# Residual stage of the first layer: rings of eight tiles, stores issued by SP five tiles behind the loads

### What is the reference?

```python
x = x + _L0_gnn_ref(_layernorm(x), ...)
x = x + _L0_ffn_ref(_layernorm(x)[None], ...)[0]     # the router needs the mean of _layernorm(x) over all nodes
x = x + _L1_gnn_ref(_layernorm(x), ...)
x = x + _L1_ffn_ref(_layernorm(x)[None], ...)[0]
```

### What was edited?

All rings of `finish0` get LONG = 8 tiles. The stores move from ScalarE to SP, which in each step issues the load of tile t and then the store of tile t-5 once that is normalised; SP also waits for the last stores. ScalarE only normalises. What each wait asks for is the same with eight in the place of four.

```diff
@@ -942,19 +942,22 @@
         def sb(name, shape, dt=F32):
             return ctx.enter_context(nc.sbuf_tensor(name, shape, dt))
 
-        xin = sb("f_xin", [P, DEPTH, D])
-        x1 = sb("f_x1", [P, DEPTH, 2, D])
+        xin = sb("f_xin", [P, LONG, D])
+        x1 = sb("f_x1", [P, LONG, 2, D])
         rd = sb("f_rd", [P, TILES])
-        st = sb("f_st", [P, DEPTH, 6])
-        mv = sb("f_mv", [P, DEPTH, 2])
-        ve = sb("f_ve", [P, DEPTH])
-        rs = sb("f_rs", [P, DEPTH])
-        shift = sb("f_shift", [P, DEPTH])
+        st = sb("f_st", [P, LONG, 6])
+        mv = sb("f_mv", [P, LONG, 2])
+        ve = sb("f_ve", [P, LONG])
+        rs = sb("f_rs", [P, LONG])
+        shift = sb("f_shift", [P, LONG])
         pS = ctx.enter_context(nc.psum_tensor("f_pS", [P, D], F32))
-        m_x = [s.sem(f"f_x{u}") for u in range(DEPTH)]
-        m_st = [s.sem(f"f_st{u}") for u in range(DEPTH)]
+        m_x = [s.sem(f"f_x{u}") for u in range(LONG)]
+        m_st = [s.sem(f"f_st{u}") for u in range(LONG)]
         m_rd, m_x1, m_bn, m_mv, m_var, m_rs, m_shift, m_xn, m_sum = (
             s.sem("f_" + n) for n in ("rd", "res", "bn", "mv", "var", "rs", "shift", "xn", "sum"))
+
+        end = (TILES // LONG, TILES % LONG - 1)
+        LAG = 5
 
         with nc.Block() as block:
             @block.sync
@@ -962,37 +965,43 @@
                 def load(i, u):
                     if not first(i):
 
-                        sp.wait_ge(m_x1, DEPTH * i + u - DEPTH + 1)
-                    sp.dma_start(xin[:, u, :], x[ds((DEPTH * i + u) * P, P), :]).then_inc(m_x[u], 16)
-
-                turns(sp, TILES, DEPTH, load)
+                        sp.wait_ge(m_x1, LONG * i + u - LONG + 1)
+                    sp.dma_start(xin[:, u, :], x[ds((LONG * i + u) * P, P), :]).then_inc(m_x[u], 16)
+
+                def store(i, u):
+                    sp.wait_ge(m_xn, LONG * i + u + 1)
+                    sp.dma_start(s.x1_d[ds((LONG * i + u) * P, P), :], x1[:, u, :, :]).then_inc(m_st[u], 16)
+
+                def step(i, u):
+                    load(i, u)
+                    if u >= LAG:
+                        store(i, u - LAG)
+                    elif not first(i):
+                        store(i - 1, u - LAG + LONG)
+
+                turns(sp, TILES, LONG, step)
+                for n in range(LAG, 0, -1):
+                    store((TILES - n) // LONG, (TILES - n) % LONG)
+                for u in range(LONG):
+                    sp.wait_ge(m_st[u], 16 * ((TILES - u + LONG - 1) // LONG))
 
             @block.scalar
             def _(act):
                 def normalise(i, u):
-                    act.wait_ge(m_shift, DEPTH * i + u + 1)
+                    act.wait_ge(m_shift, LONG * i + u + 1)
                     act.activation(x1[:, u, 1, :], x1[:, u, 0, :], ACT.Identity, bias=shift[:, u:u + 1],
                                    scale=rs[:, u:u + 1]).then_inc(m_xn, 1)
 
-                def store(i, u):
-                    act.wait_ge(m_xn, DEPTH * i + u + 1)
-                    act.dma_start(s.x1_d[ds((DEPTH * i + u) * P, P), :], x1[:, u, :, :]).then_inc(m_st[u], 16)
-
-                def step(i, u):
-                    normalise(i, u)
-                    store(i, u)
-
-                turns(act, TILES, DEPTH, step)
-                wait_stores(act, m_st)
+                turns(act, TILES, LONG, normalise)
 
             @block.gpsimd
             def _(g):
                 def root(i, u):
-                    t = DEPTH * i + u
+                    t = LONG * i + u
                     g.wait_ge(m_var, t + 1)
                     if not first(i):
 
-                        g.wait_ge(m_xn, t - DEPTH + 1)
+                        g.wait_ge(m_xn, t - LONG + 1)
                     g.sem_inc(s.passed, 1)
                     g.tensor_tensor(rs[:, u:u + 1], ve[:, u:u + 1], s.half[:, :], ALU.pow).then_inc(m_rs, 1)
                     g.wait_ge(m_rs, t + 1)
@@ -1000,16 +1009,16 @@
                     g.tensor_scalar(shift[:, u:u + 1], mv[:, u, 0:1], rs[:, u:u + 1], -1.0, ALU.mult, ALU.mult
                                     ).then_inc(m_shift, 1)
 
-                turns(g, TILES, DEPTH, root)
+                turns(g, TILES, LONG, root)
 
             @block.tensor
             def _(pe):
                 def total(i, u):
-                    pe.wait_ge(m_xn, DEPTH * i + u + 1)
+                    pe.wait_ge(m_xn, LONG * i + u + 1)
                     pe.matmul(pS[0:1, :], s.ones[:, 0:1], x1[:, u, 1, :], start=first(i) and u == 0,
-                              stop=isinstance(i, int) and (i, u) == LAST_TILE).then_inc(m_sum, 1)
-
-                turns(pe, TILES, DEPTH, total)
+                              stop=isinstance(i, int) and (i, u) == end).then_inc(m_sum, 1)
+
+                turns(pe, TILES, LONG, total)
 
             @block.vector
             def _(v):
@@ -1018,17 +1027,17 @@
                 link(v.reciprocal(rd[:, :], rd[:, :]))
 
                 def residual(i, u):
-                    t = DEPTH * i + u
+                    t = LONG * i + u
                     v.wait_ge(m_x[u], 16 * (i + 1))
                     if not first(i):
 
                         v.wait_ge(m_st[u], 16 * i)
-                        v.wait_ge(m_sum, t - DEPTH + 1)
+                        v.wait_ge(m_sum, t - LONG + 1)
                     v.scalar_tensor_tensor(x1[:, u, 0:1, :], s.acc[:, ds(t, 1), 0:D], rd[:, ds(t, 1)],
                                            xin[:, u:u + 1, :], ALU.mult, ALU.add).then_inc(m_x1, 1)
 
                 def moments(i, u, fill):
-                    t = DEPTH * i + u
+                    t = LONG * i + u
                     v.wait_ge(m_x1, t + 1)
                     v.bn_stats(st[:, u, :], x1[:, u, 0, :]).then_inc(m_bn, 1)
                     if fill:
@@ -1042,9 +1051,9 @@
                 residual(0, 0)
 
                 def step(i, u):
-                    moments(i, u, None if isinstance(i, int) and (i, u) == LAST_TILE else after(i, u, DEPTH))
-
-                turns(v, TILES, DEPTH, step)
+                    moments(i, u, None if isinstance(i, int) and (i, u) == end else after(i, u, LONG))
+
+                turns(v, TILES, LONG, step)
                 v.wait_ge(m_sum, TILES)
                 v.tensor_copy(s.xsum[0:1, :], pS[0:1, :])
```

### What did one profiled run look like?

How to read it: one execution, slowest core, us unless ns; L and a number is a source line. 1 busy time by engine, 2 the same in 40 slices (tenths; PEclk the granted TensorE clock), 3 DMA queues, 4 the chain that set the end, 5 groups by cost and what they waited for, 6 DMA issues and landing times. The chain is left out here.

```text
span 6978.1 us, 135595 instructions
## 1 busy us (share of the span) xinstructions
PE 5683.9 (81%) x27521; PEld 4651.4 (67%) x27523; DVE 4875.9 (70%) x15126; ACT 3629.8 (52%) x10138; POOL 4108.1 (59%) x4853
## 2 busy tenths in 40 slices
PE   7588889888898885799989777777777787776499
PEld 4477777767777670699965566666666666654398
DVE  5677777777777775333346788888888889888622
ACT  4344444444444443433321687888887887864133
POOL 4677777777777774100011677777777777754122
PEclk9677766777767765899999899999999999987699
DMA  5444444444444445211135888888888888865211
GB/s 147 114 129 130 129 129 128 129 129 128 129 129 129 129 120 191 81 54 54 54 111 186 267 289 285 285 287 288 287 287 287 286 288 285 287 214 188 74 54 47
DMA packets 628641, 1211.86 MB, mean 174 GB/s; under 512 B 107668, under 2 KB 334856, under 8 KB 628582
## 3 DMA queue, kind: packets, MB, share of 16 engines
q0 software_dynamic: 244608, 752.35, 35.2%
q1 hardware_dynamic: 299348, 343.26, 16.3%
q10 hardware_dynamic: 84626, 115.60, 4.8%
HBM read 1074.36 MB, written 136.43 MB: 174 GB/s over the span
## 5 line engine op out<-in xcount | busy, mean ns | idle before, releaser
L652 POOL DMA_INDIRECT e_R<-hq_d,e_idx x1856 | 1803.2, 972 | 558.1 <-issue 554.9
L1643 POOL DMA_INDIRECT h_R<-qv_d,h_idx x1856 | 1762.5, 950 | 555.6 <-issue 520.8
L1694 PE MATMUL h_pA<-h_R,h_OH 128*128 128x256 f32 x3712 | 1021.4, 437 | 499.5 <-ACT h_OH L1743 402.3
L719 PE MATMUL e_pA<-e_R,e_W 128*128 128x256 f32 x3712 | 1380.8, 552 | 0.0
L1694 PEld LDWEIGHTS h_pA<-h_R,h_OH 128*128 128x128 f32 x3712 | 797.8, 220 | 721.7 <-ACT h_OH L1743 396.4
L719 PEld LDWEIGHTS e_pA<-e_R,e_W 128*128 128x128 f32 x3712 | 1053.6, 291 | 238.0
L1679 PE MATMUL h_pK<-h_kt,h_OHT 128*128 128x256 f32 x3712 | 848.7, 381 | 25.2 <-DMA h_kt<-k_d 16.3
L1679 PEld LDWEIGHTS h_pK<-h_kt,h_OHT 128*128 128x128 f32 x3712 | 704.9, 191 | 131.4 <-DVE h_prod L1771 18.9
L757 ACT ACTIVATE e_ab<-e_dab 128x8 f32<-128x8 f32 x232 | 48.4, 209 | 1380.7 <-DVE e_dab L869 1380.7
L1743 ACT ACTIVATE h_OH<-h_OH,h_ssum,h_minus 128x128 f32<-128x128 f32 x1856 | 739.4, 480 | 7.8
L1771 DVE TENSOR_TENSOR h_prod<-h_pK,h_R 128x1024 f32<-128x1024 f32 x464 | 561.5, 1220 | 247.7 <-DMA h_R<-qv_d,h_idx 247.1
(11 more groups left out here) (317 smaller groups left out, 8683.8 us busy)
## 6 DMA issues: line engine op xcount, KB each, us to landing
h_kt<-k_d SPq DMA_DIRECT2D x928, 128.0 KB
e_drow<-drow_d SPq DMA_DIRECT2D x232, 256.0 KB
h_drow<-drow_d SPq DMA_DIRECT2D x232, 256.0 KB, 5.9
e_R<-hq_d,e_idx POOLq DMA_INDIRECT x1856
h_R<-qv_d,h_idx POOLq DMA_INDIRECT x1856
x_d<-f_x ACTq DMA_DIRECT2D x98, 256.0 KB, 2.3
gxrow<-x_d SPq DMA_DIRECT2D x98, 256.0 KB, 2.6
qv_d<-p_qvk ACTq DMA_DIRECT2D x98, 256.0 KB, 2.1
```

The source lines that it names most:

```text
L652: g.indirect_dma_start(R[:, r, n // CH, n % CH, 0:D + 1], None, s.hq_d[:, :], bass.IndirectOffsetOnAxis(ap=idx[:, h, u % IRUN, n:n + 1], a ...
L719: last = pe.matmul(pA[:, u % 2, half, n % 2, :], W[:, u % 2, n * CH + j, :], R[:, u, n, j, 0:D], start=j == 0, stop=j == CH - 1)
L1643: g.indirect_dma_start(R[:, r, n // CH, n % CH, :], None, s.qv_d[:, :], bass.IndirectOffsetOnAxis(ap=idx[:, k, r, n:n + 1], axis=0)).then_ ...
L1694: last = pe.matmul(pA[:, n // 2, n % 2, :], OH[:, u % 2, n * CH + j, :], R[:, u % DEEP, n, j, D:], start=j == 0, stop=j == CH - 1)
```

### How fast was the old version?

| what | value |
| --- | --- |
| time, median of 3 | 6981.23 us (6979.09 to 6981.49) |
| profiled execution: its own time, its span | 6980.19 us, 6978.1 us |
| first and last residual (L1027) start | 2631.7 us, 2812.4 us |
| stage, 2720 to 2760 us: busy PE, DVE, ACT, POOL | 21.74, 23.47, 12.88, 18.46 us of 40 |
| the same stretch: granted TensorE clock, DMA share, rate | 0.50, 0.62, 209 GB/s |
| the stretch before it, 2680 to 2720 us, and the one behind, 2760 to 2800: DMA share | 0.65, 0.65 |
| issue to landing, median: load of x, store | 2.2 us, 2.3 us |
| idle before the residual, by what ended it | sum on TensorE 36.7 us, store 27.5 us, load 1.1 us |
| `project0`: first and last statistics start | 13.9 us, 174.9 us |
| `project0`: issue to landing, median: load, store | 3.1 us, 3.0 us |

### What happened to the run time?

New time over old: 0.9929, so faster.

| what | before | after |
| --- | --- | --- |
| time, median of 4 | 6980.16 us (6977.78 to 6981.49) | 6929.36 us (6928.1 to 6932.21) |
| ratio, 95% interval | | 0.9929 [0.9913, 0.9944] |
| span of the profiled execution | 6978.1 us | 6927.0 us |
| residual of the first and the last tile, start | 2631.7, 2812.4 us | 2634.4, 2768.2 us |
| per tile (over 97 distances) | 1.863 us | 1.379 us |

The kernel became faster by 50.8 us. The stage itself, by the starts of its first and last residual, gives 180.7 - 133.8 = 46.9 us.

What follows compares the result with a forecast made beforehand. One tile's chain through a ring of four was taken to bound the stage; with eight slots SP's order gives 1.34 us, with jitter 1.40. 98 x (1.86 - 1.40) = 45 us saved gives 6936 us, range 6917 to 6960.

Steps and rivals of the forecast that it cites:

- What bounded the stage before: Finish stage: one tile's chain through a ring of four, 5.9 us, less 0.4, over three tiles: 1.83 us a tile.
- Two terms of the sum: Finish stage's chain: 3.4 us statistics to normalised row less 0.4; landing to residual nothing before, 0.1 us after the change.
- The share of TensorE's sum: VectorE ahead of the residual: waits 0.67 us a tile, most for TensorE's sum or the store four tiles earlier.
- The new order on SP: SP's queue: load t+1 stands behind store t-5; 7.1 us less 0.4 over five tiles, 1.34 us a tile.
- jitter: Finish stage after the change: allowance for three limits lying near, taking 1.34 to 1.4 us a tile.
- The floors close below: Other limits per tile: DMA engines full at 1.19 us, SP's two issues about 1.2, GpSimd with gaps about 1.25.
- The way to the other side: Shared load and store queue: at 158 GB/s, 2.5 us a tile, 62 us more, 7043 us; given little, slower 0.05.
- The total: Whole kernel: 98 tiles x (1.86 - 1.40) = 45 us saved, so 6936 us.

### Why was the prediction right?

The main cause of the gain is the depth of the ring that holds the result rows until they are stored. In the kernel before, the residual (VectorE's addition that makes a row) waited for the store of the tile four earlier: that store was the last thing to be ready for 79 of the 94 residuals that reuse a slot, and for the other 15 VectorE itself was late. With eight slots that wait is gone, and the stage went from 1.863 to 1.379 us a tile, 46.9 us in all. With eight slots and the stores left on ScalarE it went to 1.200 us, and the kernel took 65.3 us less than before; the same with only four slots for the loaded x gave 62.7 us. With the stores moved to SP and four slots the stage went to 1.972 us a tile, and the kernel took 9.7 us more. So the depth gives all of the gain, and the move takes part of it back. The small rings of the statistics were deepened too, but in the kernel before nothing waited for them: the normalisation that frees their slot had ended at least 4.2 us before the slot was written again by GpSimd.

- **What bounded the stage before** was said to be one tile's chain: 3.4 us from statistics to normalised row, 0.2 to the store's issue, 2.3 to land, less 0.4, over three tiles, 1.83 us. Measured 1.863. With five slots, stores that landed in 2.8 us and 0.1 us from landing to residual, such a sum over four tiles gives 1.53, and 1.542 was measured. That it is three tiles and not four, for four slots, comes of VectorE's order: the next tile's residual stands ahead of this tile's aggregate (the second statistics instruction), so a residual that waits holds the chain behind it.
- **Two terms of the sum were off and nearly cancel.** From the residual ahead to the end of the normalisation the sum counts 3.4 - 0.4 = 3.0 us; in both kernels it takes 2.7 in the median. From the landing to the residual it counts nothing in the kernel before and 0.1 us in the changed one; where the residual waited, 0.33 and 0.24 were measured. With these, and the measured landings, the sums are (2.69 + 0.17 + 2.33 + 0.33) / 3 = 1.84 us and (2.68 + 0.24 + 0.61 + 3.02 + 0.24) / 5 = 1.36 us. The mechanism holds, but that the sums agree with 1.863 and 1.379 to the hundredths is partly luck.
- **The share of TensorE's sum.** The prediction named the sum or the store as what the residual waited for, and then reckoned with the store alone, without saying why. The profile puts 36.7 us on the sum and 27.5 on the store. The store alone was right: in every tile the store landed at least 0.9 us after the sum had ended.
- **The new order on SP.** Foreseen was that load t+1 stands behind store t-5, and 1.34 us a tile from it with a landing of 2.8 us. The landing was 3.0 us, and the forecast's own sum is then (3.4 + 0.2 + 0.6 + 3.0 + 0.1 - 0.4) / 5 = 1.38 us. The 0.06 us that the prediction added as "jitter" of several close limits thus covered a later landing, which is worth 0.04; that 1.40 came so near is luck in this term. The lag alone moves the time as the sum says: with eight slots and stores three tiles behind the loads, a landing of 2.2 us makes the sum 2.03 us, 1.988 was measured, and the kernel was 9.0 us slower than before in spite of its eight slots. With the stores seven tiles behind it was 1.270 us a tile and 61.1 us faster.
- **The floors close below.** Named were 1.19 us for the DMA engines, 1.2 for SP and about 1.25 for GpSimd. With the stores seven tiles behind, SP issues every 0.60 to 0.61 us, 1.21 us a tile, the DMA engines are 0.93 busy, and the stage stops at 1.270. GpSimd's floor was put too high: with the stores on ScalarE the tiles came 1.23 us apart, and two roots began as close as 1.03 us. None of the three held the changed kernel.
- **The way to the other side,** that one queue carries no more than 158 GB/s, did not come: the one queue carried 280 GB/s in the changed kernel and 308 GB/s with the stores seven tiles behind. The Trainium skill, DMA: Bandwidth & Descriptors, in "Issuing engines are not separate DMA queues", says that DMAs of all issuing engines run on the same 16 DMA engines, and that starting them from several engines saves only the time to initiate them, "usually small relative to the DMA itself". The first half agrees with the 308 GB/s on one queue against 315 GB/s on two. The second is no safe guide in this stage: one issue of 0.6 us is small beside a landing of 3.0 us, but landings overlap and one engine's issues do not, and they add up to 1.21 us in a tile of 1.20 to 1.38 us.
- **The total.** 45 us were forecast, the stage gave 46.9, the kernel 50.8. Some of the difference lies in code that is the same in both kernels: in the second layer, from the last transposed copy ahead of the edge stage to that stage's last per-tile reduction, 2353.3 us pass in the profiled execution before and 2346.7 after. All six experiments have 2346 to 2347 us there, and the kernel before took 6971.6 us beside them instead of 6980.2. So up to 9 us of the level depend on something else than this stage; what, was not found.

### What carries over to other kernels?

Divide the chain of one tile by the tiles that it spans, and count from the instruction that really waits: where an engine issues the next tile's waiting instruction ahead of this tile's work, a ring of n slots spans n - 1 tiles. When stores are put behind loads in one issuing stream, the lag becomes a ring of its own: in this stage 3, 5 and 7 tiles of lag gave 1.99, 1.38 and 1.27 us a tile, and stores issued by the engine that makes the row gave 1.20. Give the lag all the slots there are, or leave the stores on that engine. Transfers landed later here when the stage ran faster (2.2 us at 1.86 us a tile, 3.0 at 1.38), so work the sum out again with a later landing before adding an allowance.

### What did the runs show of the hardware?

- Median landing of a 128 KB load: 2.1 to 2.2 us with the DMA engines 0.57 to 0.65 busy, 2.5 at 0.76 to 0.79, 3.0 at 0.87, 3.5 at 0.92 with loads and stores in two queues, but 3.0 at 0.93 in one queue. The quickest load of each run took 1.9 to 2.1 us.
- An issue on SP is 0.34 us in its record, but in a stream of loads and stores the next comes 0.60 to 0.61 us after it. On ScalarE a normalisation of 0.60 us and one issue fill 1.21 us.
- A wait for several things can stand in the profile against the wrong one: 36.7 us of the kernel before stood against TensorE, whose sum of the tile in question had always ended at least 0.9 us before the store landed.
- TensorE's granted clock was at the 1.2 GHz level in most of the stage, in both kernels; it was busy 21.7 of 40 us before and 14.6 of 20 us after, and with 1.01 us for a tile's sum it was no limit in either.
